# An LSTM in one core: slice 0 of both weight splits moves to GpSimd in setup

**Trace summary.** The page is one execution under the profiler, slowest core; times in us unless marked ns, Lnnn a source line. Parts: engine busy times, 40 slices in busy tenths (PEclk is TensorE's granted clock), DMA queues, the critical chain, the costliest instruction groups (busy, mean ns, idle before and its releaser), DMA issues.

```text
span 1962.7 us, 156978 instructions
## 1 busy us (share of the span) xinstructions
PE 1439.0 (73%) x67598; PEld 1096.9 (56%) x67598; DVE 1404.1 (72%) x7858; ACT 946.7 (48%) x3846; POOL 1.2 (0%) x9
## 2 busy tenths in 40 slices
PE   3577777777777777777777777777777777777764
PEld 1455555555555555555555555555555555555554
DVE  7567777777777777777777777777777777776665
ACT  3344444444544544445445444444444444444444
POOL 0000000000000000000000000000000000000000
PEclk9799999999999999999999999999999999999999
DMA  7211111111111211111111111111111111111110
GB/s 262 80 35 44 40 46 43 52 45 43 43 43 43 53 43 43 43 43 44 52 43 46 40 37 42 44 37 44 37 37 46 40 37 47 36 35 49 39 28 11
DMA packets 79681, 93.78 MB, mean 48 GB/s; under 512 B 4760, under 2 KB 70296, under 8 KB 78496
## 3 DMA queue, kind: packets, MB, share of 16 engines
q1 hardware_dynamic: 79648, 93.36, 17.5%
HBM read 17.84 MB, written 8.39 MB: 13 GB/s over the span
## 4 chain that ended last, share of the span: by engine, by line
PE 52%; DVE 33%; ACT 7%; issue 6%; DMA 1%; SPq 1%; DVEq 0%; ACTq 0%
PE rec L348 52%; DVE products L766 9%; DVE turned L751 8%; ACT gates L523 7%; DVE summed L758 4%; DVE h_win L789 4%; DVE h_win L781 2%; DVE gates L774 2%; DVE h_now L782 2%; SPq L270 1%; DVE most_parts L647 1%; DVE wx_lo L591 0%; DMA x_rows<-in_x_dram 0%; DMA seeds<-staged 0%; DVE x_most L647 0%
## 5 line engine op out<-in xcount | busy, mean ns | idle before, releaser
L348 PE MATMUL rec<-wh_parts,h_win 128*32 128x128 f16 x65536 | 1013.3, 220 | 476.1 <-DVE h_win L789 467.4
L348 PEld LDWEIGHTS rec<-wh_parts,h_win 128*32 128x32 f16 x65536 | 937.6, 97 | 653.0 <-issue 649.0
L523 ACT ACTIVATE gates<-summed 128x64 f32<-128x64 f32 x1024 | 262.4, 256 | 512.1 <-DVE summed L758 512.1
L751 DVE STREAM_TRANSPOSE turned<-rec 128x128 f32<-128x128 f32 x1024 | 324.6, 317 | 162.6 <-PE rec L348 113.4
L537 ACT ACTIVATE b_raw_then_rows<-h_win 128x64 f16 (+1 forms) x512 | 249.0, 486 | 319.8 <-DVE h_win L789 319.5
L766 DVE SCALAR_TENSOR_TENSOR products<-gates 128x48 f32<-128x48 f32 x1024 | 208.7, 204 | 121.0 <-ACT gates L523 121.0
L481 ACT ACTIVATE rec<-seeds 128x128 f32 (+1 forms) x1026 | 273.0, 266 | 7.3 <-DVE seeds L742 7.3
L529 ACT ACTIVATE tanh_c<-gates 128x16 f32<-128x16 f32 x1024 | 212.1, 207 | 131.6 <-DVE gates L774 131.6
L758 DVE TENSOR_TENSOR summed<-turned 128x64 f32<-128x64 f32 x1024 | 228.6, 223 | 17.4
L781 DVE TENSOR_TENSOR h_win<-products,tanh_c 128x16 f16<-128x16 f32 x1024 | 180.1, 176 | 78.6 <-ACT tanh_c L529 73.8
L335 PE MATMUL p_proj<-wx_hi,xt_hi 128*128 (+1 forms) x500 | 195.8, 392 | 5.2 <-DVE wx_lo L591 5.2
(11 more groups left out here) (108 smaller groups left out, 355.3 us busy)
## 6 DMA issues: line engine op xcount, KB each, us to landing
seeds<-staged SPq DMA_DIRECT2D x512, 128.0 KB
x_rows<-in_x_dram SPq DMA_DIRECT2D x32, 256.0 KB
out_dram<-b_raw_then_rows SPq DMA_DIRECT2D x32, 256.0 KB
seeds<-in_L_cond_Wx_dram SPq DMA_DIRECT2D x4, 1024.0 KB, 14.0
seeds<-in_L_cond_Wh_dram SPq DMA_DIRECT2D x4, 1024.0 KB, 23.3
b_raw_then_rows<-in_L_cond_b_dram SPq DMA_DIRECT2D x1, 1024.0 KB, 18.3
h_rows<-in_cond_dram SPq DMA_DIRECT2D x1, 16.0 KB
```

The source lines that it names most:

```text
L348: m = nc.tensor.matmul(to[j * ROWS:(j + 1) * ROWS, :].rearrange("p (g f) -> p g f", g=GATES), window(win, k, q), by_gate(w)[:, k, :, q * C ...
L523: nc.scalar.activation(gates[cut][:, 0:GATES * GC], summed[cut][:, :], ACT.Tanh, scale=unit_reg).then_inc(s_gates[cut], 1)
L751: nc.vector.transpose(turned[u % 2][:, cut * GATES:(cut + 1) * GATES, :], rec[cut][:, 0:HALF].rearrange("p (g f) -> p g f", g=GATES)).then ...
```

**Timings so far.**

| what | value |
|---|---|
| three runs, median | 1960.82 us (1958.73 to 1961.88) |
| the profiled execution's own time | 1964.48 us |
| its span | 1962.7 us |
| TensorE, VectorE, ScalarE, GpSimd busy | 73%, 72%, 48%, 0% |
| mean granted clock of TensorE | 0.994 |
| addition of h0's product to the first seed (VectorE L742) starts at | 68.47 us |
| granted clock from 53.3 to 68.5 us, from 68.5 to 100 us | 0.61, 0.87 |

**Reference program.**

```python
xW = jnp.einsum('ntd,dg->ntg', x, Wx) + b        # x: 8 x 512 x 512, Wx: 512 x 2048
def step(carry, xw_t):
    prev_h, prev_c = carry
    a = xw_t + prev_h @ Wh                       # Wh: 512 x 2048
    i = jax.nn.sigmoid(a[:, :Hd])
    f = jax.nn.sigmoid(a[:, Hd:2 * Hd])
    o = jax.nn.sigmoid(a[:, 2 * Hd:3 * Hd])
    g = jnp.tanh(a[:, 3 * Hd:])
    next_c = f * prev_c + i * g
    next_h = o * jnp.tanh(next_c)
    return ((next_h, next_c), next_h)
# 512 steps from h0 = cond, c0 = 0; the result is x + the h of every step
```

**Modification.** GpSimd scales slice 0 of the raw weight in place with two multiplications (1536 and 512 columns), waits for them and subtracts the high part (2048 columns); for the input weight first, then for the recurrent one. VectorE makes the low parts of slices 1 to 3 alone, and its recurrent maxima 0, 1 and 2 stand ahead of the input low parts 1, 2 and 3. TensorE takes the slices in the order 1, 2, 3, 0 for the first four chunks and for h0's product.

```diff
+        GATE_PARTS = ((0, 3 * H, half_scale), (3 * H, 4 * H, scale))
 # GpSimd
+            pool.wait_ge(s_wx_hi, 1)
+            pool.wait_ge(s_scales, 1)
+            for c0, c1, by in GATE_PARTS:
+                nc.gpsimd.tensor_tensor(wx_raw[:, 0, c0:c1], wx_raw[:, 0, c0:c1], by[:, WX:WX + 1].broadcast_to([P, c1 - c0]),
+                                        ALU.mult).then_inc(s_wx_pool, 1)
+            pool.wait_ge(s_wx_pool, len(GATE_PARTS))
+            nc.gpsimd.tensor_tensor(wx_lo[:, 0, :], wx_raw[:, 0, :], wx_hi[:, 0, :], ALU.subtract).then_inc(s_wx_pool, 1)
+            pool.wait_ge(s_wh_hi, 1)
+            pool.wait_ge(s_scales, 2)
+            for c0, c1, by in GATE_PARTS:
+                nc.gpsimd.tensor_tensor(wh_raw[:, 0, c0:c1], wh_raw[:, 0, c0:c1], by[:, WH:WH + 1].broadcast_to([P, c1 - c0]),
+                                        ALU.mult).then_inc(s_wh_pool, 1)
+            pool.wait_ge(s_wh_pool, len(GATE_PARTS))
+            nc.gpsimd.tensor_tensor(wh_lo[:, 0, :], wh_raw[:, 0, :], wh_hi[:, 0, :], ALU.subtract).then_inc(s_wh_pool, 1)
 # TensorE
-            for k in range(K):
-
-                pe.wait_ge(s_wx_split, k + 1)
+            for k in (1, 2, 3, 0):
+                if k:
+
+                    pe.wait_ge(s_wx_split, k)
+                else:
+
+                    pe.wait_ge(s_wx_pool, len(GATE_PARTS) + 1)
                 for chunk in range(QUADS):
-                    project(chunk % QUADS * ROWS, chunk // QUADS * P, k, PROJ_BANKS[chunk])
+                    project(chunk % QUADS * ROWS, chunk // QUADS * P, k, PROJ_BANKS[chunk], first=1, last=0)
...
-            for k in range(K):
-                pe.wait_ge(s_wh_split, k + 1)
+            for k in (1, 2, 3, 0):
+                if k:
+                    pe.wait_ge(s_wh_split, k)
+                else:
+                    pe.wait_ge(s_wh_pool, len(GATE_PARTS) + 1)
                 for cut in range(C):
-                    m = recur(p_set[:, cut * HALF:(cut + 1) * HALF], cut, h0_win, (k,), first=(k == 0 and cut == 0))
+                    m = recur(p_set[:, cut * HALF:(cut + 1) * HALF], cut, h0_win, (k,), first=(k == 1 and cut == 0))
 # VectorE
-            w_most(WH, 0, wh_raw, s_wh_in)
-            for k in range(K):
+            for k in range(1, K):
+                w_most(WH, k - 1, wh_raw, s_wh_in)
                 wx_split(k)
-            w_most(WH, 1, wh_raw, s_wh_in)
-            w_most(WH, 2, wh_raw, s_wh_in)
...
-            for k in range(K):
+            for k in range(1, K):
 
                 dve.wait_ge(s_wh_hi, k + 1)
```

More of the change, by code:

```diff
@@ L193, in lstm_residual_kernel @@
         s_wh_split = sem("wh_split")
+        s_wx_pool = sem("wx_low_from_gpsimd")
+        s_wh_pool = sem("wh_low_from_gpsimd")
         s_h0_unit = sem("h0_unit_ready")
@@ L330, in transpose_h, with project @@
                 return t
-            def project(w_at, x_at, k, bank, beside=None):
+            def project(w_at, x_at, k, bank, beside=None, first=0, last=K - 1):
                 for i, (xt, w) in enumerate(((xt_hi, wx_hi), (xt_hi, wx_lo), (xt_lo, wx_hi))):
                     m = nc.tensor.matmul(bank[:, :].rearrange("p (s g f) -> p s g f", s=K, g=GATES), xt[:, k, ds(x_at, P)], quad_columns(w, k, w_at),
-                                         start=(k == 0 and i == 0), stop=(k == K - 1 and i == 2))
+                                         start=(k == first and i == 0), stop=(k == last and i == 2))
                     if i == 1 and beside:
                         beside()
-                if k == K - 1:
+                if k == last:
                     m.then_inc(s_proj_psum, 1)
```

**Predicted.** The prediction took the first seeds' landing to bound the setup. With GpSimd and VectorE excluding each other, the setup would end at 82 us against 68.5, 13 us lost, or 11 with some overlap: 1972 us, range 1961 to 1977.

**Outcome.** The edit cost 0.55% of the run time.

The changed kernel takes 1971.16 us (median of five runs, 1968.82 to 1971.97) against 1960.01 us for the kernel before (1958.73 to 1961.88): 11.15 us slower, a ratio of 1.0055 with a 95% interval of 1.0042 to 1.0067. The profiled execution took 1971.97 us, with a span of 1970.2 us.

The account below looks back on a forecast made before the run.

Parts of the forecast that it names:

- 2 us of slack: Before the first step: TensorE's last slice of h0's product done at 66.2 us, first seeds landing at 68.35 us.
- some overlap: Setup, GpSimd and VectorE not running side by side: 11 us lost instead of 13 us.
- the landing of the first seeds: End of the stretch before the first step: set at 68.35 us, from first evacuation at 46.64 us through sixteen DMA issues.
- The order: Input stage: two maxima (4.47 us) before the last low part; first evacuation from 46.6 to about 49 us, costing 0 to 2 us.
- Exclusion in the input stage: VectorE's low parts and GpSimd's passes exclude each other: first evacuation slips by 7 to 9 us, the recurrent scale with it.
- Exclusion in the recurrent stage: From 55.5 + 8 us, about 9 us of GpSimd, 7.2 us of VectorE and two TensorE slices in sequence: 82 us.
- The price of GpSimd: Two GpSimd passes per weight: 6 to 12 us, from a 128-column one-input copy of 0.29 us.
- The strongest way to the other side: Setup: engines run side by side and the seeds' DMAs still set the end: 1961.5 us, no change; within 0.2% chance 0.30.

**Why the prediction was right, and where it was off.**

The main cause of the loss is that GpSimd's passes and VectorE's low parts (the scaled weight less its high part) ran one after the other, though on two engines. In the changed kernel VectorE's low parts stretch from 1.81 and 0.74 us to as much as 5.61 us, by 2.92 us in the input stage and 5.10 us in the recurrent one, 8.0 us in all. With GpSimd's passes left out and the order kept, the kernel took 1963.74 us instead of 1971.16; with GpSimd's three input passes added to the old kernel, into a place that nobody reads, the old kernel went to 1966.36 us from 1960.2. GpSimd's result is not what was waited for: in the changed kernel its slice was ready 6.9 and 4.7 us before VectorE's last one.

The Trainium skill ("SBUF — State Buffer", "Who interferes with whom") puts it as an exclusive lock on a shared pair of ports: a VectorE instruction with two SBUF inputs contends with a GpSimd instruction that reads SBUF, and one with at most one SBUF input, outside VectorE's two-port modes, does not. By that rule the traces agree: a low part behind GpSimd's subtraction ended 1.6 us after it, and a maximum inside the same subtraction kept its 2.27 us. The subtraction took 4.39 to 4.41 us, whether a maximum ran beside it for half of its time or a low part stood there for nearly all of it, so the engines took turns and did not share a rate. That the second input makes the difference, and not the 1536 columns that a low part writes, no run here shows.

Point by point:

- **Time and direction.** 1972 us was forecast, for the mechanism that the runs then showed; 1971.16 us was measured. That closeness is in part luck. The prediction put the input stage some 2.5 us and the recurrent one some 2 us too high; against that it counted on 2 us of slack that was not there and took another 2 us off for "some overlap", for which no row was named.
- **What bounds the setup: missed.** The prediction said that the landing of the first seeds sets the end and that about 2 us of slack lie behind the recurrent low parts. That was read from one trace, in which the core's transfers moved 159 GB/s between 38 and 48 us. In a second trace of the same kernel they moved 204 GB/s, and the first seed's addition followed TensorE's product of h0, with no slack. Nor was VectorE busy without a gap, as the prediction said: in the first trace it waits 2.19 us for ScalarE ahead of the recurrent low parts and 3.35 us for the seeds ahead of the addition.
- **The order: the shift right, its cost too small.** The new order puts two maxima ahead of the last input low part and slice 0 last on TensorE. The prediction moved the first evacuation by 2.4 us for it, and it moved by 2.6 us with GpSimd's passes left out (19.71 us after the input scale against 17.12 in the second trace of the kernel before): VectorE waits 1.24 us for ScalarE's high part of slice 1 and 3.58 us for TensorE's two slices, and makes one low part of 2.39 us less. The wait for ScalarE was not named; without it the prediction's terms put the end of the last input low part at 42.3 - 2.4 + 4.5 = 44.4 us and not at its 45.5. What failed is the cost of 0 to 2 us, partly hidden: nothing was hidden, ScalarE's start on the recurrent weight came 26.45 us after the input scale against 23.84, 2.6 us later, and the kernel took 3.5 us more (interval 1.2 to 5.1). The recurrent stage adds 0.5 us (13.62 us from ScalarE's start to the first addition against 13.08): two last slices on TensorE instead of one cost 0.85 us, and VectorE's three low parts end 0.3 us earlier than its four.
- **Exclusion in the input stage: too large.** A slip of the first evacuation by 7 to 9 us was forecast. Counted from the input scale it slipped by 5.5 us (50.77 - 28.13 against 44.70 - 27.58), 2.9 of it from the stretched low parts and 2.6 from the order: one maximum ran beside GpSimd, and the last low part came when GpSimd was done.
- **Exclusion in the recurrent stage: too large too.** The prediction let some 9 us of GpSimd, 7.2 us of VectorE and two slices of TensorE follow each other, 18.3 us in all; from GpSimd's start (59.77 us) to the first addition it was 16.5 us. GpSimd's two undisturbed passes were 2.75 and 4.4 us, and the first ran mostly while VectorE still waited for ScalarE's high part of slice 1. From ScalarE's start to the first addition the stage grew from 13.08 us to 18.71 us: 5.1 us of stretched low parts and the 0.5 us of the order.
- **The price of GpSimd.** 6 to 12 us for a weight were put from a row of 128 columns. The subtraction of 2048 columns took 4.4 us and the multiplication of 1536 columns 2.75 us, some 8 us in all with the 512 columns put at a third of the 1536: inside the bounds.

The sum from the traces: 2.6 + 2.9 us in the input stage, 0.5 + 5.1 us in the recurrent one, 11.1 us; measured 11.15 us (interval 8.2 to 13.1). From the input scale to the first addition the second trace of the kernel before takes 36.9 us. Against it the trace without GpSimd's passes takes 3.2 us more, the one with the passes into a place that nobody reads 6.5, the one with GpSimd on the input weight alone 5.4 and the changed kernel 11.2; the medians say 3.5, 6.1, 5.9 and 11.15. Counted from the first trace (38.95 us) each would be 2.0 us less, which agrees worse in all four and tells against the slack once more. That the sum agrees to 0.05 us is luck, as what follows the first addition differs by up to 2.7 us between traces.

The strongest way to the other side, the two engines side by side, did not happen. Even then the order would have left the kernel 3.5 us above, as the run without the passes shows.

**What to carry to other kernels.**

Work given to an idle GpSimd is not free for VectorE: where both read two SBUF tensors, check in the timeline whether an instruction has grown longer without any idle time, and place GpSimd's passes beside one-operand work such as maxima (not tried here beyond the one maximum that ran inside a subtraction and kept its 2.27 us). Moving a slice to the end of an accumulation also moves what the next engine waits for; count the products left after the last input arrives. And a wait that one trace names as the end should be seen in a second trace before a slack is built on it.

**What the runs showed of the hardware that was not expected.**

- Between 38 and 48 us, in which the x loads run, the core's transfers moved 159 GB/s in one execution of the kernel before and 204 GB/s in another, with the DMA engines busy for 0.52 to 0.53 of the time in both. Only in the slower one did the landing of the first seeds end the setup. What made the rates differ stays open.
- The two engines took turns instruction by instruction: GpSimd's pass of 512 columns took 2.56 us, nearly as long as its 1536 columns (2.75 us), and ended 0.90 us after the VectorE low part beside it; the next low part (1.52 us for 512 columns instead of 0.74) ended 0.54 us after that pass.
